# A transformer block on one core: projections and attention in one block, and the order of the work around it

## What was changed

The projections become functions that each engine calls at the head of the attention block, so that the block boundary between the two goes, and their buffers stay allocated through attention. The loads of pairs 0 to 2 (before: 0 and 1) are issued ahead of row 6's stores (before: ahead of row 7's), the load of pair 3 ahead of the second `max_rows`, and the rest after it. Of VectorE's work, the preparation of the weights goes to the last row of attention, and so do the normalised heads of rows 1, 3 and 5; the clearing of the value bank goes behind the first three pairs' maxima. In the third block GpSimd no longer adds rows 1 and 5, VectorE does. ScalarE runs the first row's Gelus ahead of the second half's logarithm, and only that row ahead of the routing (before: two); four rows still go beside the rounds, and three come after them (before: two). TensorE's transposes of the routing's input move ahead of the last tile of row 1, and those of its result ahead of the last row's second layer. ScalarE and GpSimd compute the weights 1 - e and e + (1 - e).

```diff
-        EARLY_LOADS = 2
+        EARLY_LOADS = 3
...
-            block = local.enter_context(nc.Block())
...
+        def rows_projected_dve(dve):
...
+        def rows_projected_sp(sp):
...
             def body(j, s, more):
                 b = 2 * j + s
-                if not more:
+                if isinstance(j, int) and b == B - 2:
                     written(sp, 0)
                     sp.wait_ge(s_kones, 1)
                     for p in range(EARLY_LOADS):
                         load(sp, (0, p, p))
...
-                for p in range(PAIRS):
-                    if p >= EARLY_LOADS:
-                        load(sp, (0, p, p))
+                rows_projected_sp(sp)
+                written(sp, 0)
+                load_v((0, 0, 0))
+                max_rows((0, 0, 0))
+                load(sp, (0, EARLY_LOADS, EARLY_LOADS))
+                max_rows((0, 1, 1))
+                for p in range(1, PAIRS):
                     load_v((0, p, p))
-                for p in range(ROWS_AHEAD):
-                    max_rows((0, p, p))
+                    if p + EARLY_LOADS < PAIRS:
+                        load(sp, (0, p + EARLY_LOADS, p + EARLY_LOADS))
                 over_rows(sp, body)
...
-                pe.wait_ge(s_zero, 1)
+                rows_projected_pe(pe)
                 pe.wait_ge(s_diag, 16 * 8)
+                pe.wait_ge(s_res, 4 * B)
                 for n in range(MAX_AHEAD):
                     for k in range(MT):
+                        if (n, k) == (0, 2):
+                            pe.wait_ge(s_v, QB * B)
                         max_tile((0, n, n), k)
                     if n >= 1:
                         max_transpose((0, n - 1, n - 1))
+                pe.wait_ge(s_zero, 1)
...
+                            if g == 1 and is_last(b) and p == PAIRS - 3:
+                                output_weights(attention_link)
+                            if g == 1 and is_last(b) and p == PAIRS - 2:
+                                feed_forward_weights(attention_link)
...
+                            if g == 4 and is_last(b) and p == HEADS_AT + 3:
+                                dve.wait_ge(s_hn, 1)
+                                for early in NORMED_BY_DVE:
+                                    normed_heads(nc.vector, early).then_inc(s_hng_dve, 1)
...
-                nc.vector.memset(psum[:, PV_BANK, :], 0.0).then_inc(s_zero, 1)
+                rows_projected_dve(dve)
+                attention_link = dve_chain(dve)
                 for n in range(MAX_AHEAD):
                     for k in range(MT):
                         max_tile((0, n, n), k)
+                nc.vector.memset(psum[:, PV_BANK, :], 0.0).then_inc(s_zero, 1)
+                second_coefs(dve, attention_link)
...
-        ADDED_BY_POOL = (1, 5)
...
-                for k, b in enumerate(ADDED_BY_POOL):
-                    pool.wait_ge(s_rn, b // HALF_ROWS + 1)
...
+                pool.wait_ge(s_ra, 4 + REBASES)
+                nc.gpsimd.tensor_tensor(u[:, :], e[:, :], f[:, :], ALU.add).then_inc(s_ef, 1)
...
                 xr_copy(0)
+                gelus(0)
+                nc.scalar.preload_act_table_set(LOG_EXP)
                 layer_norm(1, 1)
-                gelus(0)
                 xr_rows(2)
-                gelus(1)
-                nc.scalar.preload_act_table_set(LOG_EXP)
-                xr_rows(3)
...
-                done = 2
+                done = 1
...
+                nc.scalar.activation(f[:, :], e[:, :], ACT.Identity, scale=-1.0, bias=one[:, 0:1]).then_inc(s_ra, 1)
                 for b in range(done, B):
+                    if b + 2 < B:
+                        xr_rows(b + 2)
                     gelus(b)
...
+                        if (b, c) == (1, L1 - 1):
+                            pe.wait_ge(s_u, 2)
+                            pe.wait_ge(s_opc, B)
+                            for t in range(QB):
+                                ins = nc.tensor.transpose(psum[0:B, BANK_OP, t * P:(t + 1) * P], u_col[:, t, :],
+                                                          ident[:, :])
+                            ins.then_inc(s_tu, 1)
...
-                second_layer(B - 1)
                 pe.wait_ge(s_wsel, 1)
...
                 ins.then_inc(s_zt, 1)
+                second_layer(B - 1)
...
                 head_means(1)
-                for b in NORMED_BY_DVE:
-                    normed_heads(nc.vector, b).then_inc(s_hng_dve, 1)
                 head_newton(dve, link, 1)
```

More of the change, by code:

```diff
@@ L325, in over_row_pairs @@
                 body(B // 2 - 1, s, s == 0)
[L327 to L332, removed]
-            block = local.enter_context(nc.Block())
[L335 to L458, removed]
-                    b = 2 * j + s
-                    if positive(j):
-                        act.wait_ge(s_qk_out[s], QK_OUT * j)
-                    for i in range(4):
-                        act.wait_ge(s_proj, 4 * b + i + 1)
-                        nc.scalar.copy(parts[:, s, i, slot(i, 0), :], psum[:, 1 + i, :]).then_inc(s_hi, 1)
-                        if i > 0:
-                            middle(b, s, i - 1)
-                    if more:
-                        copied(b + 1, 1 - s)
-                    middle(b, s, 3)
-                    if isinstance(j, int) and b == 0:
-                        input_roots(act, 1)
-                copied(0, 0)
-                over_row_pairs(act, body)
-                act.wait_ge(s_stat, 3)
-                nc.scalar.activation(lam_sum[:, :, :], lam_sum[:, :, :], ACT.Exp).then_inc(s_exp0, 1)
-            @block.sync
-            def _(sp):
-                for dst, src in small_inputs:
-                    sp.dma_start(dst, src).then_inc(s_w, 16)
-                def body(j, s, more):
-                    b = 2 * j + s
-                    if not more:
-                        written(sp, 0)
-                        sp.wait_ge(s_kones, 1)
-                        for p in range(EARLY_LOADS):
-                            load(sp, (0, p, p))
-                    for which, dram, runs in ((0, q_dram, Q_RUNS), (1, k_dram, K_RUNS)):
-                        for t in range(2):
-                            i = 2 * which + t
-                            sp.wait_ge(s_low, 4 * b + i + 1)
-                            first_row = 0
-                            for first, count in runs:
-                                sp.dma_start(dram[b, t * H:(t + 1) * H]
-                                             .rearrange("c (d j) n -> c d j n", j=SPLITS)[:, :, first_row:first_row + count, :],
-                                             parts[:, s, i, first:first + count, :]).then_inc(s_qk_out[s], 16)
-                                first_row += count
-                    sp.wait_ge(s_v, QB * (b + 1))
-                    sp.dma_start(v_dram[b], v_out[:, s].rearrange("p a t h v -> p a (t h v)"))\
-                      .then_inc(s_v_out[s], 16)
-                over_row_pairs(sp, body)
@@ new lines, in tmp, with rows_projected_pool, body @@
+        def tmp(name, shape, dt=F32):
+            return stacks.enter_context(nc.sbuf_tensor(name, shape, dt))
+        xn = tmp("xn", [P, 2, QB, D])
+        xn_t = tmp("xn_t", [P, 2, N])
+        res = tmp("res", [P, 4, N])
+        def rows_projected_pool(pool):
+            nc.gpsimd.memset(v_out[:, :, :, :, :, :], 1.0).then_inc(s_ones, 1)
+            def body(j, s, _):
+                b = 2 * j + s
+                for i in range(4):
+                    pool.wait_ge(s_mid, 4 * b + i + 1)
+                    pool.sem_inc(s_pool_go, 1)
+                    nc.gpsimd.tensor_tensor(parts[:, s, i, slot(i, 2), :], res[:, i, :], parts[:, s, i, 1, :],
+                                            ALU.subtract).then_inc(s_low, 1)
+            over_row_pairs(pool, body)
@@ new lines, in second_coefs, with normed, body @@
+        def second_coefs(dve, link):
+            dve.wait_ge(s_exp0, 3)
+            link(nc.vector.tensor_tensor(coef[:, :, 1], lam_sum[:, 1, :], lam_sum[:, 0, :], ALU.subtract))
+            link(nc.vector.tensor_scalar(coef[:, :, 1], coef[:, :, 1], -LAMBDA_INIT, None, ALU.add))
+        def rows_projected_dve(dve):
+            def normed(b, s):
+                for t in range(QB):
+                    i = b * QB + t
+                    m, r = (mv[:, i, 0:1], rs[:, i:i + 1]) if isinstance(i, int) else \
+                        (mv[:, i, 0:1], rs[:, bass.ds(i, 1)])
+                    nc.vector.tensor_scalar(xn[:, s, t, :], x[:, i, :], m, r,
+                                            ALU.subtract, ALU.mult).then_inc(s_xn, 1)
+            def body(j, s, more):
+                b = 2 * j + s
+                if more:
+                    if positive(b):
+                        dve.wait_ge(s_xt, b)
+                    normed(b + 1, 1 - s)
+                for i in range(4):
+                    dve.wait_ge(s_hi, 4 * b + i + 1)
+                    if positive(b):
+                        dve.wait_ge(s_low, 4 * b + i - 3)
```

(107 more changed lines are left out.)

59 lines of the change are left out of this document (34 added, 25 removed).

## The computation

```python
x = X                                            # (8, 512, 128) float32
x = x + layernorm(attn(layernorm(x)))            # 16 heads, differential attention, causal
x = x + layernorm(ffn(layernorm(x)))
# attn: two softmaxes of each head over 8 columns of q and k; softmax(A1) - lam * softmax(A2), times V,
#       each head divided by its rms, times rms_scale * 0.2, then W_o
# ffn:  light = gelu(rms(x) @ w1_l + b1_l) @ w2_l + b2_l           (hidden 64)
#       heavy = gelu(rms(x) @ w1_h + b1_h) @ w2_h + b2_h           (hidden 512), for 128 chosen tokens of each row
#       chosen by s = x . routing_token and 50 steps of
#           a = 0.1 * log(8) - 0.1 * logsumexp((s + b) / 0.1);  b = -relu(s + a)
#       score exp((s + a + b) / 0.1), top 128, heavy weighted by score + (1 - score)
#       light + heavy
```

## Where the time went without the edit

| what | value |
|---|---|
| time, median of 3 runs | 831.16 us |
| profiled execution, its time and its span | 831.27 us, 829.5 us |
| PE, DVE, ACT, POOL busy | 688.5, 671.2, 523.6, 365.8 us |
| 96.0 to 111.3 us: PE busy, DMA share | 0.00 us, 0.98 |
| 111.3 to 130.0 us: PE busy, granted clock | 18.04 us, 0.50 |
| 130.0 to 146.0 us: granted clock | 0.53 |
| 146.0 to 180.0 us: granted clock | 1.00 |
| third block, from 658.5 us to the end | 171.0 us |
| feed-forward of one row on PE, late (777.84 to 788.27 us in the chain of waits) | 10.43 us |
| first step of the routing's first and second round (DVE L1454) | 733.54, 744.52 us |
| last operation of the top-128 and its weights (DVE L1477) ends | 802.49 us |
| last copy of the feed-forward (ACT L1150) ends | 804.36 us |

### Its profile

How to read it: one execution, slowest core, us unless ns; L and a number is a source line. 1 busy time by engine, 2 the same in 40 slices (tenths; PEclk the granted TensorE clock), 3 DMA queues, 4 the chain that set the end, 5 groups by cost and what they waited for, 6 DMA issues and landing times. The chain is left out here.

```text
span 829.5 us, 23447 instructions
## 1 busy us (share of the span) xinstructions
PE 688.5 (83%) x7520; PEld 414.0 (50%) x7520; DVE 671.2 (81%) x1770; ACT 523.6 (63%) x1030; POOL 365.8 (44%) x951
## 2 busy tenths in 40 slices
PE   0876369999999999999999999999998591699970
PEld 0443135555555555555555555555553291276760
DVE  6666558898988989898988889898985459678888
ACT  0545204777777877777777777777778352488741
POOL 4445303555565656555565656555565621000000
PEclk9998655999999999999999999999999796699995
DMA  4699981212222221212122221212200000000003
GB/s 133 239 376 385 352 273 33 67 50 69 54 67 64 55 70 48 70 48 70 53 65 64 55 70 48 70 48 70 53 4 3 1 2 1 0 1 1 1 2 101
DMA packets 67498, 67.03 MB, mean 81 GB/s; under 512 B 10002, under 2 KB 58068, under 8 KB 67412
## 3 DMA queue, kind: packets, MB, share of 16 engines
q1 hardware_dynamic: 67412, 65.84, 25.7%
HBM read 33.17 MB, written 31.72 MB: 78 GB/s over the span
## 5 line engine op out<-in xcount | busy, mean ns | idle before, releaser
L927 DVE TENSOR_REDUCE nmax<-psum 128x1 f32<-128x512 f32 (+3 forms) x768 | 408.4, 594 | 50.2 <-PE psum L770 49.7
L898 ACT ACTIVATE probs<-psum 128x512 f32<-128x512 f32 x640 | 346.9, 597 | 125.0 <-PE psum L798 124.7
L766 PE MATMUL psum<-k_st,q_st 48*128 48x512 bf16 (+3 forms) x1024 | 263.5, 311 | 21.3 <-DVE psum L977 20.6
L703 POOL TENSOR_SCALAR_AFFINE_SELECT probs<-probs 128x256 f32<-128x256 f32 (+1 forms) x448 | 188.4, 441 | 183.7 <-ACT probs L898 183.6
L798 PE MATMUL psum<-q_st,k_st 51*128 51x512 bf16 (+3 forms) x1024 | 212.7, 302 | 5.1 <-ACT probs L898 4.7
L768 PE MATMUL psum<-diag_r,diag_l 64*128 64x128 bf16 x1024 | 206.5, 223 | 0.0
L770 PE MATMUL psum<-diag_r,diag_l 64*128 64x64 bf16 x1024 | 184.7, 192 | 0.0
L815 PE MATMUL psum<-probs,v_aug 128*17 128x512 f32 (+3 forms) x2048 | 164.9, 440 | 1.2 <-POOL probs L703 1.2
L770 PEld LDWEIGHTS psum<-diag_r,diag_l 64*128 64x128 bf16 x1024 | 100.6, 98 | 42.1 <-issue 5.6
L766 PEld LDWEIGHTS psum<-k_st,q_st 48*128 48x128 bf16 x1024 | 87.7, 94 | 35.7 <-DVE psum L977 21.0
L798 PEld LDWEIGHTS psum<-q_st,k_st 51*128 51x128 bf16 x1024 | 68.5, 94 | 68.2 <-ACT probs L898 37.9
(11 more groups left out here) (174 smaller groups left out, 801.6 us busy)
## 6 DMA issues: line engine op xcount, KB each, us to landing
q_st<-q_scratch SPq DMA_DIRECT2D x128, 96.0 KB, 2.4
k_st<-k_scratch SPq DMA_DIRECT2D x128, 96.0 KB, 2.5
q_scratch<-probs SPq DMA_DIRECT2D x16, 384.0 KB, 3.3
k_scratch<-probs SPq DMA_DIRECT2D x16, 384.0 KB, 3.1
v_scratch<-v_out SPq DMA_DIRECT2D x8, 544.0 KB, 3.5
v_aug<-v_scratch SPq DMA_DIRECT2D x64, 68.0 KB, 1.9
q_scratch<-probs SPq DMA_DIRECT2D x16, 256.0 KB, 3.1
k_scratch<-probs SPq DMA_DIRECT2D x16, 256.0 KB, 2.9
```

What stands on the lines that cost most here:

```text
L703: ins = nc.gpsimd.affine_select(out=v, in_=v, compare_op=ALU.is_ge, fill=0.0, base=0, pattern=[[0, v.shape[1]], [1, P]], channel_multiplie ...
L766: nc.tensor.matmul(bank[:, a * w:(a + 1) * w], q_st[r0:r0 + KR, s, qb * P:w], k_st[r0:r0 + KR, s, 0:w], start=True, stop=False)
L898: nc.scalar.activation(probs[:, p % 2, g, j % 2], psum[:, exp_bank(p, j), :], ACT.Exp, scale=SCALE).then_inc(s_prob, 1)
L927: nc.vector.tensor_reduce(nmax[:, p % 2, qb, combos[0]:combos[-1] + 1:2], bank[:, 0:len(combos) * w].rearrange("p (a n) -> p a n", n=w), A ...
```

## Forecast, written ahead of the run

The prediction took TensorE's waits at the block boundary and in the third block, and TensorE setting the feed-forward's end, as decisive: -15 - 3.0 - 1.8 + 1 = -18.8 us, so 812.4 us, range 806.5 to 820.

## Timing with the edit

The kernel now needs 1.7% less time.

The changed kernel takes 816.77 us (median of 4 runs, 815.05 to 817.36). The kernel before takes 831.12 us over all its runs beside it (829.42 to 832.59). The ratio is 0.9834, with a 95% interval from 0.9809 to 0.9860, so the kernel is 14.35 us faster. The profiled executions have spans of 829.5 and 815.6 us, 13.9 us apart.

The account below looks back on a forecast made before the run.

Parts of the forecast that it names:

- The boundary term: Block boundary: TensorE's first maximum tile at 95.5 us, first Exp at 117.8 us; 15.8 us less, counted as 15.
- way to a slower kernel: Early loads and stores delay each other, extra rows run at low clock, VectorE's moved work delays last pairs; near 835 us; 0.03.
- The heads: Third block: TensorE's wait of 3.00 us for row 1's heads goes, as VectorE has them ready; 3.0 us less.
- The adds: Third block: twelve adds beside GpSimd took 5.14 us, sixteen alone take 4.29 us; over two halves 1.8 us less.
- Feed-forward and routing: Last block: routing about 9.9 us earlier and one more feed-forward row of 10.43 us behind it cancel; net 1 us more.
- the early weights: Weights ahead of the last second layer win back part of what follows at 804.34 us; no separate size given.
- The low clock at the start of the routing: Before the routing's first round, an idle TensorE at the low clock may cost 2 to 4 us more.

## Looking back

### Why the prediction was right, and in which terms it was off

The prediction was 812.4 us with a range from 806.5 to 820; measured were 816.77 us. The direction and the main cause were right, the gain was forecast as 18.8 us and came as 14.35 us.

**The main cause is the wait of TensorE at the block boundary.** The prediction said that TensorE stands still for 20.62 us only because the block ends with SyncE's last store, that the first maximum tile could come at 95.5 us and the first Exp at 117.8 us. They came at 93.98 and 118.11 us. With only this wait put back into the changed kernel, the first tile came at 112.22 us behind 20.58 us of waiting, and the kernel took 833.81 us, 17 us more than the changed kernel and 0.3% more than the kernel before. Of the 17 us, 14.1 us are there at the first copy of values; 2.6 us come in the second pair, from a wait of 1.79 us for rows of maxima that SyncE issues late and a fall of the clock behind it. All other parts of the change together brought nothing: at the second pair's values that run is 4.45 us behind the kernel before, and up to the end it makes good 2.45 us of them.

That the first Exp was met to 0.3 us is in part luck. The first tile did not need the operation at 95.3 us that the prediction took for the last result of the projections (it reduces `lam_sum`), but the last `res`, and came 1.5 us earlier than forecast. From there to the first Exp it then took 24.1 us and not 22.3 us.

**The boundary term was 15 us and measured 12.3 us where the second pair begins.** Of the 15.5 us at the first Exp about 3 us went at once: TensorE stood 2.28 us at its first tile of pair 3, whose load SyncE issues only at 116.22 us, behind the stores and the first rows of maxima. The prediction did not price this load, which the change puts behind the stores. Loading pair 3 early did not win the time back (816.93 us): TensorE then waited 2.65 and 1.31 us for rows of maxima, which SyncE issues too, and its clock fell behind the second of these waits.

**The step that was missing is what VectorE's moved work costs at the end of attention.** The prediction named it only as part of the way to a slower kernel, and put no term into the sum; the last pairs gave 5.7 us back. Of this, 2.1 us are GpSimd's masks: four took 5.13 us instead of 2.20 us, because VectorE's three multiplications, pushed back behind the weights, fell upon them, and in the last row of attention the stretch from VectorE's reciprocals in pair 6 to those in pair 7 took 8.28 us. With the weights moved away the same multiplications ran 2 us ahead of the masks and the stretch was 6.22 us, as in the kernel before; in three other runs with both the weights and the multiplications in this row it was 8.56 us. Another 2.9 us, between the reciprocals of pairs 5 and 6, are a fall of TensorE's granted clock from 1.00 to 0.50 that also came in a run some 9.6 us ahead of anything moved, and stayed away in two others, behind the same work of TensorE. In the three other runs with the same last row the fall was shorter, and they lost 3.5 us in all. So the clock's part belongs, as far as eight profiled executions can tell, to the execution and not to the change.

**The heads: 3.0 us were forecast, 4.15 us measured** as the difference of the last block with and without the three multiplications in it (167.95 against 163.8 us). The prediction counted TensorE's wait; the rest goes with the clock. Without the wait TensorE works on and has the full clock back 3.6 us into the block, with it only after 8.6 us, and the projections of the first row take 1.88 us instead of 2.71 us. The wait itself hangs on which of two engines is served first: VectorE and GpSimd began the same multiplication within 0.02 us of each other, and VectorE took 3.00 us where GpSimd ran undisturbed, but 1.21 us in a run where GpSimd had to wait, and TensorE's wait was 1.21 us there. With the masks' loss the move is worth about nothing: with the heads back in the last block the kernel took 816.38 us.

**The adds: 1.8 us forecast, 1.8 us seen.** From the first adds to the bn_stats of the input it was 5.2 us for twelve adds beside GpSimd and 4.29 us for sixteen without it, twice 0.9 us. No run isolated this; the trace alone shows it.

**Feed-forward and routing: 1 us more forecast, 2.0 us more measured.** The mechanism was as predicted: the earlier routing and the row behind it nearly cancel, the idle TensorE loses its clock, the early weights win something back. The sizes were off. The routing's start gains 7.2 us by the order and not 9.9 us, because part of the 9.32 us of waiting before was TensorE at the low clock: the same five tiles of row 1 took 7.44 us in the kernel before (mean clock 0.62) and 4.70 us with the old order in the changed kernel (clock 1.00). The low clock at the start of the routing, put at 2 to 4 us, cost 0.9 us in the profiled execution of the changed kernel and 2.3 us in another with the same last block, where TensorE worked 3 and almost 9 us at 0.50 behind 7.61 us of waiting. The early weights won 2.1 us. As times, the kernel with the old order put back took 813.66 us against 816.77 us; their intervals overlap.

The low clock at the five tiles is also why the last block shrank by 7.2 us, where the heads, the adds and the order give 4.15 + 1.8 - 2.0 = 3.95 us: 2.7 us of the other 3.2 us are these five tiles. Whether they owe their clock to the change or to the execution was not tried.

So the sum reached the range, and came near the time, because misses went opposite ways, which is luck: about 2.7 us too much at the boundary and 5.7 us that were not in it, against 3.4 us more than counted in the last block.

### What to carry to other kernels

A block boundary makes every engine wait for the last one, and an engine that only issues transfers can be the last: look at what ends the first wait behind it, and ask whether the work needs it. VectorE's multiplications with both inputs in SBUF, moved into its idle time, were free ahead of GpSimd's masks and cost 2.1 us upon them: place such work by the rows of both engines, and price it where it lands, not where it leaves. When one of two parallel chains is started earlier by taking work out of its way, count the work that now stands behind it, and what the other chain does with the gap: here the routing began 7.2 us earlier, and the feed-forward, with a row of 10.43 us behind the rounds and a low clock at its start, ended 4.2 us later. A part that one profiled execution puts at 2 us can be as much as the clock moves it: look at the same stretch in every run that shares it.

### What the runs showed of the hardware

- VectorE's multiplication of 128x1024 float32 with both inputs in SBUF took 1.2 us undisturbed, and GpSimd's took 1.93 us. Where both began within 0.02 us of each other, one ran undisturbed and the other waited: VectorE 3.00 us beside GpSimd's 1.93 us in one run, GpSimd 3.01 us beside VectorE's 1.21 us in another. Four of GpSimd's masks took 5.13 us when three of these multiplications fell upon them.
- The granted clock of TensorE at one place of the program fell in six executions and stayed in two behind the same 160 matmuls, and the fall came 0.4 to 1.3 us behind the same instruction. TensorE then ran 3.4 us at the lower level of 1.2 GHz in five of them, and 6.8 us in the profiled execution of the changed kernel; the stretch took 1.5 us and 2.9 us more.
- Behind the same 7.6 us of waiting at the start of the routing, TensorE worked 3 to 4 us at 1.2 GHz in three executions and 8 to 9 us in three others. Against each other this is 1.0 to 1.4 us of time.
